# Matmuls of two PSUM banks take turns in a two-layer graph attention kernel

### What is the reference?

```python
for l in range(2):
    m_left  = einsum('bsh,oh->bso', h, W_left[l])
    m_right = einsum('bsh,oh->bso', h, W_right[l])
    u_left  = einsum('bih,bjh->bij', h, m_left) / sqrt(384)
    u_right = einsum('bih,bjh->bij', h, m_right) / sqrt(384)
    u = u_left * adj_tri + u_left * diag_mask + u_right * swapaxes(adj_tri, 1, 2)
    e = exp(u) * adj
    attention = e / (sum(e, axis=2, keepdims=True) + 1e-10)
    h_lin = einsum('bsh,oh->bso', h, W_lin[l]) + b_lin[l]
    h = relu(layer_norm(matmul(attention, h_lin), ln_a[l], ln_b[l]))
return layernorm(x + h)
```

### Which lines change?

For every slot but the first, the matmuls of blocks 0 and 1 of `project` take turns, bank by bank; the third block stays alone. In `linear` the two halves take turns, and so do the two halves in `context_part`, with each half's j = 0 before both halves' j = 1. The waits for several groups are gathered ahead of the pair, and the semaphores of the pair are raised at its last two matmuls. The matmuls themselves, and their number, are the same.

```diff
--- before.py
+++ after.py
@@ -364,21 +364,22 @@
                                                    w_stage[:, 2, o, k * P:(k + 1) * P], ident[:, :])
                     last.then_inc(wt_done, 1)
 
-            def project(s, c):
-
-                if c < NS:
-                    pe.wait_ge(hl_full_ready, s.done(NS, c + 1 - NS))
-                if c == 0 and not is_first(s):
+            def project(s, blocks):
+
+                for c in blocks:
+                    if c < NS:
+                        pe.wait_ge(hl_full_ready, s.done(NS, c + 1 - NS))
+                if blocks[0] == 0 and not is_first(s):
                     pe.wait_ge(ht_hi_ready, s.done(NH, NH))
                     pe.wait_ge(ht_lo_ready, s.done(NH, NH))
                 for w, side in ((wr, 0), (wl, 1)):
-                    if c == 0 and s.first_quad and s.phase == STREAMS:
+                    if blocks[0] == 0 and s.first_quad and s.phase == STREAMS:
                         pe.wait_ge(w_hi_ready, (2 + side + 1) * NH)
                         pe.wait_ge(w_lo_ready, (2 + side + 1) * NH)
                     at = side * S
                     for k in range(NH):
                         for a, b in PASSES:
-                            if c == 0 and is_first(s):
+                            if blocks[0] == 0 and is_first(s):
                                 if (a, b) == ("hi", "hi"):
                                     pe.wait_ge(ht_hi_ready, k + 1)
                                     pe.wait_ge(w_hi_ready, side * NH + k + 1)
@@ -386,21 +387,26 @@
                                     pe.wait_ge(w_lo_ready, side * NH + k + 1)
                                 else:
                                     pe.wait_ge(ht_lo_ready, k + 1)
-                            last = nc.tensor.matmul(proj[c][:, at:at + S], w[a][:, s.layer, k, c * P:(c + 1) * P],
-                                                    ht[b][:, s.half, k, :],
-                                                    start=(k == 0 and a == b), stop=(k == NH - 1 and b == "lo"))
-                last.then_inc(g_done, 1)
-
-            def linear(s, i):
-                pe.wait_ge(g_lo_ready, s.done(NH, i + 1))
-                if i == 0 and s.first_quad and s.stream == 0:
+                            for c in blocks:
+                                last = nc.tensor.matmul(proj[c][:, at:at + S], w[a][:, s.layer, k, c * P:(c + 1) * P],
+                                                        ht[b][:, s.half, k, :],
+                                                        start=(k == 0 and a == b), stop=(k == NH - 1 and b == "lo"))
+                                if side == 1 and k == NH - 1 and b == "lo":
+                                    last.then_inc(g_done, 1)
+
+            def linear(s):
+
+                pe.wait_ge(g_lo_ready, s.done(NH, NS))
+                if s.first_quad and s.stream == 0:
                     pe.wait_ge(wt_lo_ready, NH * (s.layer + 1))
                 for k in range(NH):
                     for a, b in PASSES:
-                        last = nc.tensor.matmul(proj[i][:, 0:H], ht[a][:, s.half, k, i * P:(i + 1) * P],
-                                                wt[b][:, s.layer, k, :],
-                                                start=(k == 0 and a == b), stop=(k == NH - 1 and b == "lo"))
-                last.then_inc(hl_done, 1)
+                        for i in range(NS):
+                            last = nc.tensor.matmul(proj[i][:, 0:H], ht[a][:, s.half, k, i * P:(i + 1) * P],
+                                                    wt[b][:, s.layer, k, :],
+                                                    start=(k == 0 and a == b), stop=(k == NH - 1 and b == "lo"))
+                            if k == NH - 1 and b == "lo":
+                                last.then_inc(hl_done, 1)
 
             def scores(s, j):
                 if j == 0:
@@ -420,35 +426,35 @@
                     pe.wait_ge(sum_ready, s.done(1, 0))
                     pe.wait_ge(normed_ready if before.layer == 0 else centred_ready, before.done_layer(NS, NS))
 
-            def context_part(s, i, j):
+            def context_part(s, j):
                 for a, b in PASSES:
                     wide = HL if b == "hi" else H
-                    last = nc.tensor.matmul(ctx_ps[:, i, 0:wide], pt[a][:, j, i * P:(i + 1) * P],
-                                            hl[b][:, j, 0:wide],
-                                            start=(j == 0 and a == b), stop=(j == NS - 1 and b == "lo"))
-                if j == NS - 1:
-                    last.then_inc(ctx_done, 1)
+                    for i in range(NS):
+                        last = nc.tensor.matmul(ctx_ps[:, i, 0:wide], pt[a][:, j, i * P:(i + 1) * P],
+                                                hl[b][:, j, 0:wide],
+                                                start=(j == 0 and a == b), stop=(j == NS - 1 and b == "lo"))
+                        if j == NS - 1 and b == "lo":
+                            last.then_inc(ctx_done, 1)
 
             def context(s):
                 context_bank_free(s)
                 pe.wait_ge(p_lo_ready, s.done(NS, NS))
-                for i in range(NS):
-                    for j in range(NS):
-                        context_part(s, i, j)
+                for j in range(NS):
+                    context_part(s, j)
 
             def slot(s):
                 prev = s.shift(-1)
-                project(s, 0)
-                project(s, 1)
                 if is_first(s):
+                    project(s, (0,))
+                    project(s, (1,))
                     transpose_lin(0, range(NH))
                 else:
+                    project(s, (0, 1))
                     context(prev)
-                project(s, 2)
-                linear(s, 0)
+                project(s, (2,))
+                linear(s)
                 if s.first_quad and 1 <= s.phase <= NH:
                     transpose_lin(1, (s.phase - 1,))
-                linear(s, 1)
                 scores(s, 0)
                 scores(s, 1)
 
@@ -464,8 +470,7 @@
                 context_bank_free(LAST)
                 for j in range(NS):
                     pe.wait_ge(p_lo_ready, LAST.done(NS, j + 1))
-                    for i in range(NS):
-                        context_part(LAST, i, j)
+                    context_part(LAST, j)
 
             run_slots(slot, pe, first, last)
```

### Where does the old version spend its time?

The page is one execution under the profiler, slowest core; times in us unless marked ns, Lnnn a source line. Parts: engine busy times, 40 slices in busy tenths (PEclk is TensorE's granted clock), DMA queues, the critical chain, the costliest instruction groups (busy, mean ns, idle before and its releaser), DMA issues.

```text
span 975.6 us, 18827 instructions
## 1 busy us (share of the span) xinstructions
PE 961.3 (99%) x6626; PEld 959.6 (98%) x6626; DVE 770.0 (79%) x1696; ACT 517.2 (53%) x1069; POOL 384.5 (39%) x424
## 2 busy tenths in 40 slices
PE   9999999999999999999999999999999999999994
PEld 8999999999999999999999999999999999999994
DVE  4877898768977788777887688877888777986777
ACT  4555555456545455455554555554655555555552
POOL 1222563234641356323553235521545315642243
PEclk9999999999999999999999999999999999999998
DMA  8833245332442334513354224532246232462101
GB/s 214 174 94 70 54 109 127 67 71 65 109 121 49 71 72 103 136 49 55 90 105 115 60 45 103 130 77 66 40 107 149 70 63 50 103 149 66 34 17 49
DMA packets 306990, 85.26 MB, mean 87 GB/s; under 512 B 271312, under 2 KB 306896, under 8 KB 306896
## 3 DMA queue, kind: packets, MB, share of 16 engines
q1 hardware_dynamic: 304784, 83.07, 37.9%
q10 hardware_dynamic: 2112, 0.98, 0.4%
HBM read 58.85 MB, written 25.17 MB: 86 GB/s over the span
## 4 chain that ended last, share of the span: by engine, by line
PE 96%; DVE 1%; DMA 1%; issue 1%; ACT 0%; POOL 0%; SPq 0%; POOLq 0%; ACTq 0%; DVEq 0%
PE proj L389 42%; PE proj L400 20%; PE score L411 20%; PE ctx_ps L426 14%; DMA w_stage<-in_L_gnn_W_right 1%; POOL zy L865 0%; DVE zy L753 0%; SPq L264 0%; DVE wt_lo L616 0%; PE spare L363 0%; DVE stats L691 0%; DVE masked L659 0%; DVE out_stats L723 0%; DVE h_t L621 0%; POOLq L82 0%
## 5 line engine op out<-in xcount | busy, mean ns | idle before, releaser
L508 ACT CAST g_hi<-proj 128x512 fp32r<-128x512 f32 x192 | 112.8, 588 | 183.8 <-PE proj L389 183.8
L846 POOL TENSOR_TENSOR hl_lo<-hl_full,hl_hi 128x384 fp32r<-128x384 f32 x128 | 144.3, 1139 | 101.3 <-ACT hl_hi L513 101.3
L389 PE MATMUL proj<-ht_hi,wr_hi 128*128 128x256 f32 x576 | 162.1, 281 | 0.0
L389 PE MATMUL proj<-ht_hi,wr_lo 128*128 128x256 f32 x576 | 161.9, 281 | 0.1
L389 PE MATMUL proj<-ht_hi,wl_lo 128*128 128x256 f32 x576 | 161.9, 281 | 0.0
L389 PE MATMUL proj<-ht_lo,wl_hi 128*128 128x256 f32 x576 | 161.8, 281 | 0.0
L389 PE MATMUL proj<-ht_lo,wr_hi 128*128 128x256 f32 x576 | 161.5, 280 | 0.0
L389 PE MATMUL proj<-ht_hi,wl_hi 128*128 128x256 f32 x576 | 161.4, 280 | 0.0
L644 DVE TENSOR_TENSOR g_lo<-proj,g_hi 128x512 fp32r<-128x512 f32 x192 | 129.7, 675 | 18.0 <-ACT g_hi L508 17.0
L400 PE MATMUL proj<-wt_hi,ht_hi 128*128 128x384 f32 x384 | 130.9, 341 | 0.0
L400 PE MATMUL proj<-wt_lo,ht_hi 128*128 128x384 f32 x384 | 129.9, 338 | 0.0
(11 more groups left out here) (86 smaller groups left out, 2325.4 us busy)
## 6 DMA issues: line engine op xcount, KB each, us to landing
x_res<-in_x SPq DMA_DIRECT2D x32, 384.0 KB, 3.9
z_rows<-zy SPq DMA_DIRECT2D x32, 384.0 KB, 2.5
tiles<-z_rows SPq DMA_DIRECT2D x128, 96.0 KB, 3.0
tiles<-in_x SPq DMA_DIRECT2D x126, 96.0 KB, 3.2
out<-zy SPq DMA_DIRECT2D x31, 384.0 KB, 2.7
adj_tiles<-in_adj SPq DMA_DIRECT2D x128, 64.0 KB, 2.7
adj_stage<-in_adj SPq DMA_DIRECT2D x32, 256.0 KB, 3.1
w_stage<-in_L_gnn_W_right SPq DMA_DIRECT2D x2, 576.0 KB, 6.4
```

Of the source, the lines that this page charges most:

```text
L389: last = nc.tensor.matmul(proj[c][:, at:at + S], w[a][:, s.layer, k, c * P:(c + 1) * P], ht[b][:, s.half, k, :], start=(k == 0 and a == b) ...
L508: nc.scalar.copy(g["hi"][:, c, :], proj[c][:, :]).then_inc(g_hi_ready, 1)
L846: nc.gpsimd.tensor_tensor(hl["lo"][:, i, 0:H], hl_full[:, i, :], hl["hi"][:, i, 0:H].bitcast(F32), ALU.subtract).then_inc(hl_lo_ready, 1)
```

### What were the times without the change?

| | |
|---|---|
| time, median of 3 | 980.55 us (979.78 to 983.06) |
| the profiled execution's own time | 977.38 us |
| its span | 975.6 us |
| granted TensorE clock, mean | 0.996 |
| TensorE busy (matmul / weight load) | 961.3 / 959.6 us, 99% / 98% |
| VectorE, ScalarE, GpSimd busy | 770.0 (79%), 517.2 (53%), 384.5 us (39%) |
| chain of waits, by engine | TensorE 96%, VectorE 1%, DMA 1%, issue 1% |
| chain of waits, by line | L389 (project) 42%, L400 (linear) 20%, L411 (scores) 20%, L426 (context) 14% |
| TensorE's waits in total | 2.1 us for pt_lo, 1.4 us for ident, 0.2 us for g_lo |

### What was predicted before the run?

TensorE, busy for 99% of the span, was taken as the bound; no rate gain plus waits of 14 us at most, taken as 10 for overlap, gave 990 us, range 973 to 1002.

### Did it help?

The edit hardly moved the run time (+0.44%).

The changed kernel takes 986.23 us (median of 5, 985.31 to 987.18) where the kernel before takes 981.35 in the same comparison (979.78 to 983.06). The ratio is 1.0044, 95% interval 1.0028 to 1.0061: slower by 0.44%. The profiled execution took 985.31 us, its span is 983.6 us, the mean granted clock 0.996 as before.

What follows compares the result with a forecast made beforehand.

Steps and rivals of the forecast that it cites:

- No gain in rate: TensorE's matmuls: a switch between banks takes 0.12 us, as a step inside a bank does, so turns would not speed them up.
- The forecast's other way: Over 4,200 matmuls, turns hide a bank dependence of about 0.01 us each: 40 us less; faster by over 0.3% given 0.17.
- VectorE's first g_lo 1.5 us later in a slot of layer 1: VectorE's first g_lo must wait for ScalarE's cast of block 0, starting at 460.74 rather than 459.20.
- About 1.2 us of the delay reaches ht_lo, so 0.7 to 0.8 us of idle TensorE in phases 6 and 7: VectorE hardly waits before ht_lo, whose slack is 0.4 us, so the next projection waits in two of eight stages.
- Phases 0 and 1 have slack enough: In phases 0 and 1 VectorE is later by only 0.7 us against slacks of 0.8 to 1.0, so no loss.
- 0.1 us in each of four stages: Linear layer's halves end together, pushing add_bias of half 0 back by 1.6 us; allowance of 0.1 us in four stages.
- The term for the waits: Idle TensorE over the kernel: 8 quads x (2 x 0.7 + 4 x 0.1) = 14 us at most, taken as 10.

### Why was the forecast wrong in its size?

**The cause, outright.** The kernel became slower because blocks 0 and 1 of the projections now end together, so block 0 is ready 2.1 us later, and the other engines, each with a fixed order of work, start late on it. With that pair of projections alone in turns the kernel took 984.67 us beside 980.48 (ratio 1.0042); with everything in turns but that pair it took 979.37 (0.9993); all changes together gave 1.0044. With all turns and gathered waits in place but other work of ScalarE and VectorE moved into the time in which they waited for block 0, it took 979.46 us beside 982.76, with steady slots as long as those of before, so neither the turns nor the gathering of waits costs by itself; the lateness does.

**No gain in rate: right.** The forecast read from one switch between banks, 0.12 us like every other step, that turns would not speed up the matmuls. In the changed kernel 36 matmuls take 4.28 us and were 4.27, and 18 of the linear layer 3.18 as before. The forecast's other way, that turns hide a dependence on the bank and save 40 us, does not show in these runs. (It was put at 945 us; 40 us less than 981 is 941.) What the two banks were good for was another thing: while block 1 was being computed, ScalarE and VectorE emptied block 0. That agrees with the Trainium skill, page "Perfetto Trace Analysis", section "Matmuls", which has independent groups rotate through banks so that emptying one overlaps the next group's matmuls; turns within the pair took that overlap away for block 0, and here VectorE's idle time ahead of g_lo went from 18.0 to 67.7 us.

A slot below is one pass through projections, context product, linear layer and scores; eight of them, phases 0 to 7, make a quad, and 8 quads the kernel. "Late" is measured from the start of the slot.

**VectorE's first g_lo 1.5 us later in a slot of layer 1: right.** Measured 1.42 us.

**"About 1.2 us of the delay reaches ht_lo, so 0.7 to 0.8 us of idle TensorE in phases 6 and 7": this step failed.** In phase 6 the last g_lo was still 0.93 us late, but ht_lo only 0.20, inside its slack of 0.4, and no projection waited for it. The forecast took VectorE as busy without a wait from the context statistics to ht_lo. Its timeline before had 0.47 us of idle time ahead of the second bias and 0.12 ahead of out_shift; both are gone in the changed kernel, and with them went 0.73 us of the delay. An out_shift of 128x2 elements that lasted 0.97 us and now takes 0.15 looks like slack too, but out_var, a step earlier, went from 0.17 to 1.04, so it gave nothing. What did get through was 0.2 us in phase 7, at the context product: pt_lo was 0.42 us late, 0.20 by ht_lo and 0.22 by two mask operations that ended behind GpSimd's. With VectorE's transpose moved into the gap ahead of the late g_lo, and nothing else, pt_lo came 0.26 us earlier and the wait went away.

**"Phases 0 and 1 have slack enough": failed.** The forecast followed VectorE alone there and put it 0.7 us late. The last g_lo was 0.8 us late in phase 0 and 1.2 us in phase 1. VectorE alone accounts for 0.64 and 0.83 of that, near the forecast and inside the slack (so late it still was with the ReLU ahead of the cast, and the scores did not wait); the rest came by a second way, through ScalarE: its ReLU stands behind the cast of block 0, GpSimd's residual, masks and std stand behind the ReLU, and VectorE waits for std (1.26 us in phase 1, before 0.89). The scores then cost 0.19 us in phase 0 and 0.29 in phase 1, a late second step included, which is 0.48 of the 0.78 us that a quad lost; the other 0.3 is the context product, 0.2 in phase 7 and 0.09 in phase 1. With the ReLU ahead of the cast and nothing else, a quad fell from 119.13 to 118.67 us (118.35 before) and the scores waited no more. With VectorE's transpose moved ahead of g_lo as well, block 0 still late, it fell to 118.35 and the kernel took 979.46 us.

**The paired linear layer, "0.1 us in each of four stages": failed, small.** It costs nothing in any steady slot, but 1.1 us once in the first slot, where it must wait for both g_lo behind other first-slot work; the forecast didn't look there. With all turns but those of the projections, a quad took 118.35 us as before.

**The sum.** The term for the waits was 8 quads x 1.8 us = 14 us, taken as 10; the slots show 8 x 0.78 = 6.2 us, and the timing 4.9 us (4.2 with the projections' part alone). The time, 986.2 us, lay inside the range of 973 to 1002, but the size was forecast twice too large. The traces differ by 8.0 us and the medians by 4.9: the kernel before was profiled in an execution of 977.38 us, 4.0 below its median, the changed one 0.9 below. In the three other kernels whose steady slots were those of before (both moves with turns, both moves without turns, turns without those of the projections), the second slot of the first quad was 0.2, 1.1 and 2.4 us longer in the profile, by a wait for a g_lo; that such waits are what an ordinary execution of before has and its profile lacks is likely and not shown.

### What carries over to other kernels?

When two groups of matmuls are interleaved, the first one's result comes later by the whole length of the second; price that, and look for a gain in rate only if a step across banks is already shorter in the trace. To price a late result, follow every engine whose fixed order has work behind it, not only the one that reads it, and count every idle stretch behind it as slack. An operation that lasts far longer than its usual time is a wait as well, but not slack to rely on: here the 0.8 us that left one step came back in another. A late result need not be cured by giving up the order: other work moved into the gap, on ScalarE and on VectorE, took the whole steady cost away here.

### What did the runs show of the hardware?

Some VectorE operations last until GpSimd's running instruction ends. Of the 32 out_shift (128x2 elements) of the kernel before, 22 last 0.81 to 0.97 us and end 0.01 to 0.02 us behind a GpSimd operation; the other 10 take 0.14 to 0.16. In phase 6 of the changed kernel out_var begins at 471.72 and lasts 1.04 us, to 472.76; GpSimd works on its offset until 472.74:

```profile
470.75 1.99 POOL L870 TENSOR_TENSOR zy<-zy,c_row 128x384 f32<-128x384 f32 x2 [1.52 <-ACT zy L538]
```

In phase 1, with GpSimd idle, the same out_var takes 0.17 us. Not every operation is held: out_moments, of the same size, took 0.24 us for its two at 471.45, while GpSimd was at that work. The Trainium skill, page "SBUF — State Buffer", section "Who interferes with whom", has VectorE and GpSimd share a pair of ports under an exclusive lock: a VectorE instruction that reads two inputs from SBUF, or runs in a two-port mode, contends for it, and in the latter case the one that comes second blocks fully for the other's whole instruction. The trace agrees for out_shift and the mask operations of 128x128, which read two inputs from SBUF; out_var reads one, its 0.87 us of blocking is measured, and in which mode it ran no run shows. Such a wait stands in no bracket, and where it falls moves with the order of the work.

A wait that TensorE meets costs more than its own length here: in phase 0 of the changed kernel the scores start 0.07 us late, and their second matmul comes 0.28 us behind the first and not 0.17, 0.11 us more.

```profile
501.16 0.52 PE L405 MATMUL proj<-wt_lo,ht_hi 128*128 128x384 f32 x2
501.59 0.44 PE L417 MATMUL score<-g_hi,ht_hi 128*128 128x384 f32 x1
501.87 0.34 PE L417 MATMUL score<-g_hi,ht_lo 128*128 128x384 f32 x1
```
